# First attention layer: two heads share the partitions of a scan, edge sums ride on the denominators' scan, own rows arrive masked, and the gathers of u are split

## What was changed

The heads are scanned two at a time: the partitions hold one block for two heads, where they held two blocks for one head. For this, TensorE builds for each block a copy of (source row minus own row) on both halves of the partitions (`dup`, `dup_less`), and ScalarE copies it from PSUM. The sums of the 16 edge features, which had scans of their own, become one row per head and one row for the count in the operands of the denominators' scan; ScalarE copies those rows. The rows of layer 0 that the layer reads as own rows are multiplied by their mask in layer 0, on VectorE, with a mask that two more DMAs load there. Of the 8 gathers of u for a pair, 4 move from the first attention layer to the second. The PACE tables of layer 0 and of the first attention layer are replaced.

The core of the diff:

```diff
+                step(g.affine_select(out=o, in_=o, compare_op=ALU.not_equal, fill=fill, base=base, pattern=pattern,
+                                     channel_multiplier=1))
+
+            for half in range(2):
+                c = 64 * half
+                for m, fill in ((dup[half], 1.0), (dup_less[half], -1.0)):
+                    fill_where_zero(m, [[0, 2], [-1, 64]], -c, fill)
+                fill_where_zero(pick_sum[:, c:c + H1], [[-1, H1]], -(c + 32))
+                fill_where_zero(pick_count[:, c:min(c + 64, HR)], [[0, min(64, HR - c)]], -(c + 36))
...
-            run(P0, loads0, "agg1", ("rows", lambda i, l: store_rows(P0, T1, i, l, D)))
+            def late0(i, l):
+                for half, hs in enumerate(HALF):
+                    sp.dma_start(MB[l][hs, :], mask_of(LAST, 64, pair(i, l), half)).then_inc(late_mask[l], 16)
+
+            def more0(i, l):
+                if not isinstance(i, int) or i + 1 < P0.n(l):
+                    late0(i + 1, l)
+
+            for l in range(L):
+                late0(0, l)
+            run(P0, loads0, "agg1", ("last", more0), ("rows", lambda i, l: store_rows(P0, T1, i, l, D)))
...
-                    load(P, l, MB[l][hs, :], mask_of(own, 64, q, half))
-                    load(P, l, MC[l][32 * half:32 * half + 32, :], mask_of(neg, 32, q, half))
+                    if own is not None:
+                        load(P, l, MB[l][hs, :], mask_of(own, 64, q, half))
+                    load(P, l, MC[l][neg_rows * half:neg_rows * (half + 1), :], mask_of(neg, neg_rows, q, half))
...
-            run(P1, lambda i, l: loads12(P1, i, l, pair(i, l, True), own_x1, SAMEN, LAST, NEGN), "eas1",
+            run(P1, lambda i, l: loads12(P1, i, l, pair(i, l, True), own_x1, SAMEN, None, NEGN, 64), "drn",
...
-                for h in range(2):
-                    for j in range(J):
-                        c = (2 * j + h) * D
-                        rows_to(u_in[n_ % 2], URING[n_ % 2][:, c:c + D], TU, DSTC, (NQ - 1 - n_) * J2 + h * J + j)
+                for j in range(J):
+                    rows_to(u_in[n_ % 2], URING[n_ % 2][:, j * D:j * D + D], TU, DSTC, (NQ - 1 - n_) * J2 + j)
...
-            gathers(P2, "tT", [(FIRSTC, TILE, D, T2)])
+            gathers(P2, "dT", [(FIRSTC, TILE, D, T2, (0, 1)), (DSTC, DTILE, D, TU, (1,))])
...
             def layer1(i, l):
                 P = P1
-                yield from both_tiles(P, i, l, 12, 2 * J)
-                yield from pe(P, i, l, "hold1", lambda l: sum_mm(PB[l][0:36, 0:W], (a_src, XS[l][:, :]), (a_dst, XD[l][:, :]),
+
+                def spread_x(place, step, half):
+
+                    if (yield P.place(place)):
+                        t.wait_ge(spread_steps[l], i * SPREAD_STEPS + (SPREAD_FIRST + step))
+                        after(P, i, l, "hold1", True)
+                        sum_mm(PA[l][:, 0:W], (dup[half], XS[l][:, :]), (dup_less[half], XD[l][:, :]))\
+                            .then_inc(spread_steps[l], 1)
+
+                yield from both_tiles(P, i, l, 10, 2 * J)
+                yield from pe(P, i, l, "hold1", lambda l: sum_mm(PB[l][0:HR, 0:W], (a_src, XS[l][:, :]), (a_dst, XD[l][:, :]),
                                                          (a_edge, EA[l][:, :])))
-                for h in range(H1):
-                    yield from pe(P, i, l, "dx" if h == 0 else f"sb{h - 1}",
-                                  lambda l: mm(PB[l][:, 0:W], head(h), RW[l][0:36, W:2 * W]))
-                    yield from pe_next(P, i, l, f"b{h}", lambda l: mm(PA[l][:, 0:W], head(h), RW[l][0:36, 0:W]))
+                yield from spread_x("logit", 0, 1)
+                yield from spread_x("mc0", 2, 0)
+                for k in range(4):
+                    if k == 0 and (yield P.place("den1")):
+                        t.wait_ge(spread_steps[l], i * SPREAD_STEPS + (SPREAD_FIRST + 4))
+                    yield from pe(P, i, l, "den1" if k == 0 else f"s{k - 1}",
+                                  lambda l: mm(PB[l][:, 0:W], heads(k ^ 1), RW[l][0:HR, W:2 * W]))
+                    yield from pe_next(P, i, l, f"b{k}", lambda l: mm(PA[l][:, 0:W], heads(k ^ 1), RW[l][0:HR, 0:W]))
                 def loop_edge(l):
-                    mm(PA[l][0:36, 0:W], a_edge, EAS[l][:, :])
-                    return mm(PB[l][0:36, 0:W], a_cnt, EAS[l][:, :])
-                yield from pe(P, i, l, "sb3", loop_edge)
+                    mm(PA[l][0:HR, 0:W], pick_sum[0:HR, :], H[l][0:HR, :])
+                    return mm(PB[l][0:HR, 0:W], pick_count[0:HR, :], H[l][0:HR, :])
+                yield from pe(P, i, l, "s3", loop_edge)
...
+                def spread_x(place, step, o):
+
+                    if (yield P.place(place)):
+                        a.wait_ge(spread_steps[l], i * SPREAD_STEPS + (SPREAD_FIRST + step))
+                        a.activation(o[l][:, :], PA[l][:, 0:W], ACT.Copy).then_inc(spread_steps[l], 1)
+                yield from each(P, i, l, "logit", on(Y, HR), on(PB, HR), ACT.Copy, scale=v["heads"][0:HR, :])
+                yield from spread_x("lg", 1, XS1)
+                yield from spread_x("mx0", 3, XS)
+                yield from each(P, i, l, "dw", lambda l: RW[l][0:HR, :], lambda l: RW[l][0:HR, :], ACT.Exp)
+                for c in (32, 96):
+                    yield from each(P, i, l, "exp", lambda l: RW[l][c:c + 5, W:2 * W], lambda l: PB[l][c:c + 5, 0:W],
+                                    ACT.Copy)
...
+                if (yield P.place("norm2")):
+                    d.wait_ge(late_mask[l], i * (16 * 2) + 16 * 2)
+                yield from tt(P, i, l, "norm2", on(Y), on(Y), on(MB), ALU.mult)
...
             def layer1(i, l):
                 P = P1
-                yield from held(P, i, l, True)
-                n = 36
+                n = HR
+                yield from scans(P, i, l, "cat", ("hold0", "hold1"), "hold1", 1, on(XD), on(MA), on(PB), R64, R64, back=True)
...
-                yield from scans(P, i, l, "exp", ("den0", "den1"), "den1", 3, on(H), on(RW), on(RW, 128, W), R4, R4R, back=True)
-                yield from scans(P, i, l, "den1", ("eas0", "eas1"), "eas1", 4, on(EAS), on(MA), on(EA), R64, R64, back=True)
-                yield from tt(P, i, l, "eas1", on(XS), on(XS), on(XD), ALU.subtract)
-                for h in range(H1):
-                    yield from tt(P, i, l, f"b{h}", on(WD), on(PB), on(XS), ALU.mult)
-                    yield from scans(P, i, l, f"wd{h}", (f"sa{h}", f"sb{h}"), f"s1{h}", 5 + h, lambda l: S[l][h],
-                          on(PA), on(WD), R64, R64, back=True)
+                yield from scans(P, i, l, "ec1", ("den0", "den1"), "den1", 3, on(H), on(RW), on(RW, 128, W), R4, R9R, back=True)
+                for k in range(4):
+                    s_, x_ = S[l][k ^ 1], (XS1, XS)[k % 2]
+                    yield from tt(P, i, l, f"a{k}", on(WD), on(PB), on(x_), ALU.mult)
+                    if (yield P.place(f"wd{k}")):
+                        d.wait_ge(P.s[l], P.at(i, l, f"wd{k}"))
+                        c, carry = 5 + k // 2, f"s1{k // 2}"
+                        if k % 2 == 0:
+                            d.wait_ge(CARRY[carry], i * L + (carried[carry] + l))
+                            before = CAR[:, c:c + 1]
+                        else:
+                            before = S[l][k][:, 0:1]
+                        d.tensor_tensor_scan(s_[:, ::-1], PA[l][:, 0:W][:, ::-1], WD[l][:, ::-1], before, ALU.mult, ALU.add)\
+                            .then_inc(P.s[l], 1)
+                        if k % 2:
+                            d.wait_ge(P.s[l], P.at(i, l, f"s{k}"))
+                            d.tensor_copy(CAR[:, c:c + 1], s_[:, 0:1]).then_inc(CARRY[carry], 1)
```

More of the change, by code:

```diff
@@ L40 @@
 EPS = 1e-5
+HR = 101
+WALL_COLUMNS = 3968
 LN2 = float(np.log(2.0))
@@ L129, in program @@
         MA, MB, MC = (lanes(n, W) for n in ("MA", "MB", "MC"))
-        EA, EAS = (lanes(n, W) for n in ("EA", "EAS"))
+        EA, XS1 = (lanes(n, W) for n in ("EA", "XS1"))
         TILE, TILEO = (lanes(n, J * 128) for n in ("TILE", "TILEO"))
@@ L145, in program @@
         w_msgs, w_msgd, w_updx, w_upda = mat(128), mat(128), mat(128), mat(128)
-        g_h = [mat(128) for _ in range(H1)]
+        g_pair = [mat(128) for _ in range(4)]
+        dup, dup_less = ([mat(128) for _ in range(2)] for _ in range(2))
         g_sum = mat(128)
-        a_src, a_dst, a_self = mat(36), mat(36), mat(36)
-        a_edge, a_cnt = mat(36), mat(36)
+        a_src, a_dst, a_self, a_edge = mat(HR), mat(HR), mat(HR), mat(HR)
+        pick_sum, pick_count = mat(HR), mat(HR)
         w_q, w_k, w_v, w_skip, w_ek, w_ev = (mat(128) for _ in range(6))
@@ L158, in program @@
                      "bc", "bo", "wb1", "wb2", "wb3", "bk", "bv", "be", "hb0", "hb1", "hb2", "hb3", "bproj", "wcol", "wb",
-                     "cb", "sp0", "cvec", "mean", "var", "bs", "bt", "m64", "t0", "t1", "eps", "tiny", "cb0", "cb1", "bproj1"]
```

(111 more changed lines are left out.)

29 lines of the change are left out of this document (14 added, 15 removed), and 14 rows, old and new, of the table PACE.

## What the kernel has to compute

```python
loop_attr = segment_sum(edge_attr, dst) / maximum(cnt, 1.0)[:, None]
ea = concatenate([edge_attr, loop_attr])            # 16 features of an edge
alpha = a_src_n[src2] + a_dst_n[dst2] + a_edge      # 4 numbers for an edge
alpha = where(alpha >= 0, alpha, 0.2 * alpha)
amax = segment_max(alpha, dst2)
ae = exp(alpha - amax[dst2])
attn = ae / segment_sum(ae, dst2)[dst2]
agg = segment_sum(xw[src2] * attn[:, :, None], dst2)  # xw: 4 heads x 64
proj = (agg.reshape(n, 256) + bias) @ Wp + bp
out = layer_norm(x + elu(proj))
```

## Baseline

| | before |
|---|---|
| median of three executions | 6899.73 us |
| the profiled execution's own time | 6902.53 us |
| its span | 6900.6 us |
| granted TensorE clock, mean of the span | 0.846 |
| TensorE matmul (PE) busy | 5759.2 us (83%) |
| VectorE (DVE) busy | 5190.2 us (75%) |
| ScalarE (ACT) busy | 3583.4 us (52%) |
| GpSimd (POOL) busy | 4810.6 us (70%) |

### Its profile

One profiled execution on the slowest core, in us unless ns is written; L12 is line 12 of the kernel. 1 busy time (PEld: TensorE's weight loads), 2 busy tenths in 40 slices (PEclk: granted clock), 3 DMA queues, 4 the chain that ended last, 5 costly groups with the idle time before them and its releaser, 6 DMA issues.

```text
span 6900.6 us, 82809 instructions
## 1 busy us (share of the span) xinstructions
PE 5759.2 (83%) x14069; PEld 2356.0 (34%) x14069; DVE 5190.2 (75%) x7922; ACT 3583.4 (52%) x6256; POOL 4810.6 (70%) x3791
## 2 busy tenths in 40 slices
PE   4898998878967888888888887777777698878887
PEld 2444444434432222222222222333333244433333
DVE  3666666656758999999999995788888744458886
ACT  2888888875641222222222222344444387768886
POOL 4888888888878888888888810654444188877777
PEclk9999999989986677777777776777777799989999
DMA  2777777786542222222222211554544389975553
GB/s 62 188 185 187 184 189 187 186 145 118 118 92 44 50 47 49 49 49 48 49 50 48 49 26 25 135 131 131 136 127 129 87 212 215 217 171 113 111 120 71
DMA packets 983017, 780.86 MB, mean 113 GB/s; under 512 B 683389, under 2 KB 882567, under 8 KB 982844
## 3 DMA queue, kind: packets, MB, share of 16 engines
q1 hardware_dynamic: 791644, 611.76, 37.0%
q0 software_dynamic: 191200, 167.53, 12.5%
HBM read 417.82 MB, written 360.80 MB: 113 GB/s over the span
## 4 chain that ended last, share of the span: by engine, by line
PE 35%; DVE 25%; issue 15%; SPq 14%; ACT 7%; DMA 2%; DVEq 1%; POOL 1%; ACTq 0%; POOLq 0%
PE PA L841 21%; PE PB L841 12%; SPq L465 8%; DVE BIG L1338 5%; ACT SQ L1079 4%; DVE XD L1338 4%; SPq L450 3%; SPq L453 2%; DVE MX L1338 2%; DVE WD L1364 1%; DVE Y L1364 1%; DVE H L1364 1%; PE PA L926 1%; DMA UN<-MB 1%; DVE Y L1338 1%
## 5 line engine op out<-in xcount | busy, mean ns | idle before, releaser
L686 POOL DMA_INDIRECT TILE<-T,MAPV x800 | 1095.0, 1369 | 921.7 <-issue 527.4
L1079 ACT ACTIVATE SQ<-SQ 128x500 f32<-128x500 f32 (+2 forms) x1800 | 1091.8, 616 | 108.4 <-DVE SQ L1407 68.1
L1079 ACT ACTIVATE SQ<-PA,VEC 128x500 f32<-128x500 f32 x950 | 638.3, 672 | 705.5 <-PE PA L841 589.3
L841 PE MATMUL PA<-SQ,AVG 128*128 128x500 f32 x1200 | 693.1, 667 | 50.3 <-ACT SQ L1079 48.0
L702 POOL DMA_INDIRECT BIG<-T,MAPV x400 | 496.4, 1241 | 265.5 <-issue 265.5
L807 POOL DMA_INDIRECT out<-ROWS,SCATI x400 | 530.8, 1327 | 207.7 <-issue 119.7
L702 POOL DMA_INDIRECT BIG<-x,DSTI x400 | 506.3, 1266 | 188.3 <-issue 121.3
L702 POOL DMA_INDIRECT URING<-TU,DSTI x400 | 539.1, 1348 | 121.9 <-issue 119.2
L702 POOL DMA_INDIRECT MAPV<-MAP,SRCI x400 | 525.8, 1314 | 123.6 <-issue 121.3
L702 POOL DMA_INDIRECT BIG<-x,SRCI x400 | 506.0, 1265 | 121.9 <-issue 121.9
L733 POOL DMA_INDIRECT MAP<-MAPV,SCATI x400 | 504.2, 1261 | 122.0 <-issue 119.2
(11 more groups left out here) (279 smaller groups left out, 12012.4 us busy)
## 6 DMA issues: line engine op xcount, KB each, us to landing
T<-ROWS SPq DMA_DIRECT2D x150, 448.0 KB
MA<-MASKS SPq DMA_DIRECT2D x400, 125.0 KB
T<-ROWS SPq DMA_DIRECT2D x300, 112.0 KB
XD<-xT SPq DMA_DIRECT2D x200, 125.0 KB
XG<-BIG POOLq DMA_DIRECT2D x50, 500.0 KB
XN<-H SPq DMA_DIRECT2D x200, 125.0 KB
UN<-MB SPq DMA_DIRECT2D x200, 125.0 KB
MB<-MASKS SPq DMA_DIRECT2D x200, 125.0 KB
```

The lines of the kernel that those rows point to most:

```text
L686: g.indirect_dma_start(tile[l][0:TE, c:c + cols], None, table, bass.IndirectOffsetOnAxis(index(q * J2 + h * J + j), 0)).then_inc(P.got[l], 16)
L841: return t.matmul(o, a, b, start=start, stop=stop)
L1079: a.activation(o(l), in_(l), f, **kw).then_inc(P.s[l], 1)
```

## A guess before measuring

TensorE at a clock of about 0.86 was to bound the first attention layer at 36 to 37 us a pair, saving about 325 us; less some 30, 20 and 10 elsewhere, -260 us gave 6640 us, range 6520 to 6790.

## Measured

Change in run time: -7.6%.

The kernel after takes 6379.6 us (6373.85 to 6382.42, three executions) where the kernel before took 6899.73: a ratio of 0.9243, 95% interval 0.9222 to 0.9264, or about 520 us less. The forecast was 6640 with a range of 6520 to 6790, so the direction was right and the size was half of what came.

What follows compares the result with a forecast made beforehand.

Steps and rivals of the forecast that it cites:

- its clock decides: First attention layer: TensorE's matmuls, some 31 us a pair at full clock; at about 0.86 expected, 36 to 37 us a pair.
- VectorE's remaining work: First attention layer: VectorE's 39.8 us a pair loses about 10 us and is left with 30.
- GpSimd's (33 to 34: First attention layer: gathers fall from 24 to 20 a pair, 1.65 us each, or 33 to 34 us with the store.
- VectorE would hold TensorE up less often: First attention layer: the reason given for TensorE's granted clock to rise from 0.73 to about 0.86.
- The costs elsewhere: Outside the first attention layer, time given back: second attention layer some 30 us, layer 0 some 20, constants about 10.
- the 20 us of its gathers: Second attention layer, 20.2 us a pair: gathers grow from 13 to 20 us, GpSimd draws level, some 30 us given back.
- the added multiplication: Layer 0: a multiplication and two loads more a pair while TensorE limits it, some 20 us given back.
- A slower time: First attention layer: clock stays 0.73, TensorE keeps 43 us a pair, about 6960 us; chance of over 0.2% slower 0.07.

## Looking back

### Why the prediction was right in direction and half in size

**The main cause.** In the first attention layer of the old kernel a pair of edge blocks took 43.7 us, of which VectorE was busy 39.9; in the new kernel it takes 33.1, of which VectorE is busy 29.4 (1,186.5 us over 29.75 pairs, and 1,152.1 over 39.25, in the same 1,300 us of each trace). VectorE's work set the pace of the old layer, and taking a quarter of it away is the main cause of the gain: the layer went from 2,251 to 1,721 us, and the rest of the kernel together changed by under 10 us. Of the 10.5 us that VectorE lost, 5.0 are the head scans, four for eight, since a scan of 128 partitions takes the 1.25 us that one of 64 took; 2.5 are the two scans of the edge sums; the rest are two elementwise operations and carry copies. When the new kernel's head scans were run twice, 5 us more for VectorE in each of 50 pairs, the time rose by 253 us to 6632.3; run three times, it was 6929.9, the whole gain gone.

**What else the gain needed.** GpSimd's gathers lay right below VectorE: 39.4 us a pair with 24 gathers. With all gathers of u left in this layer the new kernel took 6641.2 us, half of the gain. With the gathers split and VectorE's work left as it was, the old kernel took 6906.6, no gain at all. With an even order of the steps the new kernel took 6675.7, since VectorE then waits for TensorE; so the new order table is a condition too, while the old amount of VectorE's work, 1,995 us for 50 pairs, could not have fitted into 1,721 us in any order. And TensorE has to be done with a pair in 33.1 us: it is busy 29.7 us of it at a clock of 0.99. At the old clock of 0.72 the same matmuls would take about 41 us, an estimate from these numbers; that was not tried.

**The step that failed: "its clock decides", and the clock was put at about 0.86.** The prediction took VectorE's remaining work (30 us a pair; measured 29.4) and GpSimd's (33 to 34; both engines now pass a pair in 33.1) rightly, and then put TensorE above them: its matmuls, some 31 us at full clock, would hold a pair at 36 to 37 us at the guessed clock. Measured, the clock was 0.99 and TensorE was busy 29.7 us a pair, so it fell below the other two. At full clock the prediction's own sum would have been led by GpSimd's 33 to 34 us, or 475 to 525 us for the layer, where 531 were measured. The guess gave the clock one reason to rise, that VectorE would hold TensorE up less often, and left out a second, that the new head matmuls (those that spread the heads' factors over the partitions) have 101 contraction rows in place of 36. When the old kernel's head matmuls were given 101 rows, with zeros in the added rows of their weights and VectorE's work as it was, the granted clock of the layer rose from 0.72 to 0.89. How much of the new kernel's 0.99 is owed to the rows was not separated.

**What the old kernel's clock did not show.** That TensorE was busy 89% of the time at a clock of 0.73 made it look like the limit of the old layer. VectorE waited for it only 13 us in 1,300 there, and with the 101 rows TensorE's busy time fell from 1,161 to 966 us while the time fell by only 29 us, to 6869.0: VectorE alone held the old layer at 43 us a pair. VectorE's 30 us and the gaps that it had before, some 3.7 us, would have come to 33.7 us a pair and about 490 us for the layer. That this is so near was in part luck: the gaps of the new kernel have the same sum, but VectorE now waits 69 us in 1,300 for TensorE, and with the even order its gaps are about 10 us a pair.

The Trainium skill says, on the page Perfetto Trace Analysis, in Identifying the Most-Contended Engine, that the busy share of matmuls is not a good measure of how close TensorE is to its limit, while for VectorE and GpSimd the busy share is a fair one. This case agrees on both: TensorE's 89% became 74% with more rows, at nearly the same time, while VectorE's 91% left no room. The reason that the Trainium skill gives there, that pipelined instructions look smaller in a trace, is not the one seen here: TensorE's busy time was long because its clock was low.

**The clock.** The prediction had it rise because VectorE would hold TensorE up less often. It rose more than that, to 0.99, and only part of it is VectorE's doing: with VectorE's work given back it is 0.89, and with only the matmul's rows changed in the old kernel it is 0.89 as well. Which of the remaining differences of the two matmul streams (rows, four matmuls more, order) makes up the rest was not separated. In the old kernel a rise to 0.89 was worth 29 us; what it is worth in the new one was not tried.

**The costs elsewhere.** 60 us were put down for the second attention layer, layer 0 and the constants. Measured: 13 us in the second layer, and the start of the first attention layer is 6 us earlier, not later; that is no more than kernels with the same layer 0 differ (the first scan starts at 2,046 us in the old kernel and at 2,040 with the split alone). So of the 260 us that the forecast was off, some 206 lie in the layer and some 53 in these costs. The largest of these terms came from a misread stage. The first attention layer of the old kernel ended at 4,297 us, not at about 4,170 as said ahead of the prediction, so the stretch from 4,140 to 5,150 us that was read as the second layer began within the first. The second layer takes 1,208 us, 24 us a pair and not 20, and the 20 us of its gathers fit below that. That layer 0 shows no cost of the added multiplication may be due to its new order table; the two were not separated.

**The other side.** A slower time was said to need a clock that stays low and a TensorE that holds the layer at 43 us. The clock did not stay low. Had it done so, the estimate of about 41 us a pair above is not far from that, but no run shows it.

### What to carry to other kernels

When several engines are nearly full in a stage, ask of each which waits of the others end on it: in the old kernel an engine at 89% on which hardly anybody waited was worth 0.4%. Such a run tells only that another engine holds the stage as well; it does not tell that the first may stay slow once the other is relieved. So work out a pace for every engine, the busy time of a pair at the clock that is to be expected plus gaps, and take the longest; here VectorE, GpSimd and TensorE's low clock were three floors close together, and leaving GpSimd's in place cost half of the gain. The split alone was worth 0 us, the rest alone 260, and both together 520. Where a scan runs along the free axis on half of the partitions, put a second independent scan on the other half.

### What the runs showed of the hardware

Scans of 500 elements took 1,257 ns on 64 partitions and 1,254 on 128 (the head scans of the two kernels), and 1,248 on 4:

```profile
L1338 DVE TENSOR_TENSOR_SCAN MX<-MC,CAR,Y 4x500 f32<-4x500 f32 x30 | 37.4, 1248 | 1.1
```

TensorE's granted clock moved between its two levels (0.50, 1.2 GHz, and 1.00, 2.4 GHz) within the old kernel's layer, with 0.50 in a stretch in which TensorE had been busy all the time; with 101 rows in the head matmuls in place of 36, the added rows of their weights all zeros, its mean in the layer rose from 0.72 to 0.89, though TensorE was then busy for a smaller share of the time. The prediction had left the rows out; the runs do not tell why they matter.
